# Projection weights on ScalarE's DMA queue, and the fourth lead tile's statistics ahead of the third's normalising

**Profiler page.** How to read it: one execution, slowest core, us unless ns; L and a number is a source line. 1 busy time by engine, 2 the same in 40 slices (tenths; PEclk the granted TensorE clock), 3 DMA queues, 4 the chain that set the end, 5 groups by cost and what they waited for, 6 DMA issues and landing times.

```text
span 243.5 us, 4552 instructions; the slowest of 8 cores (242.2 to 243.5 us)
## 1 busy us (share of the span) xinstructions
PE 222.7 (91%) x1610; PEld 180.5 (74%) x1610; DVE 206.9 (85%) x352; ACT 194.1 (80%) x333; POOL 146.9 (60%) x133
## 2 busy tenths in 40 slices
PE   5879889899887998899999998978899999999995
PEld 5847787678886998899988997966764445555574
DVE  2468997799999999999999999999965899899431
ACT  2338999999996699999999999995559778965420
POOL 3022689995583595999999999997576000031010
PEclk9999999999999999999999999999999999999999
DMA  6998900001206438950000000000000000001111
GB/s 125 258 324 253 288 23 4 1 5 61 114 1 207 140 109 249 285 223 0 3 3 0 3 0 0 3 0 0 3 1 4 0 0 0 3 0 43 43 45 45
DMA packets 4672, 17.47 MB, mean 72 GB/s; under 512 B 1237, under 2 KB 1493, under 8 KB 2986
## 3 DMA queue, kind: packets, MB, share of 16 engines
q1 hardware_dynamic: 4650, 17.18, 23.0%
HBM read 16.09 MB, written 1.09 MB: 71 GB/s over the span
## 4 chain that ended last, share of the span: by engine, by line
PE 49%; POOL 5%; DVE 5%; issue 1%; DVEq 0%; POOLq 0%
PE y L1108 11%; PE aux L1156 10%; PE y L1012 9%; PE aux L981 4%; PE dbu L981 4%; POOL pp L572 3%; PE aux L989 3%; DVE hh L1372 3%; PE y L1139 2%; POOL ut L572 2%; PE dbu L989 2%; PE dbu L1156 1%; PE dbu L329 1%; DVE ut L1372 1%; PE y L999 1%
## 5 line engine op out<-in xcount | busy, mean ns | idle before, releaser
L572 POOL TENSOR_TENSOR pp<-hh,cb 128x1024 f32<-128x1024 f32 (+2 forms) x24 | 50.7, 2128 | 5.9 <-DVE hh L1372 3.8
L690 ACT ACTIVATE w<-delta,neg_a 128x512 f32<-128x512 f32 x64 | 43.2, 707 | 0.4 <-DVE hh L1372 0.4
L981 PE MATMUL dbu<-bs,dut 128*128 128x128 f32 x256 | 32.4, 277 | 2.6 <-DVE w L1348 2.1
L981 PEld LDWEIGHTS dbu<-bs,dut 128*128 128x128 f32 x256 | 30.5, 192 | 4.9 <-issue 3.3
L690 ACT ACTIVATE w<-dsum,neg_a 128x512 f32<-128x512 f32 x48 | 31.4, 710 | 0.0
L710 ACT ACTIVATE bs<-dut,bt 128x512 f32<-128x512 f32 x44 | 30.9, 708 | 0.0
L1108 PE MATMUL y<-w,delta 128*128 128x512 f16 x128 | 28.9, 379 | 0.8 <-DVE delta L1431 0.8
L1012 PE MATMUL y<-ident,pp 128*128 128x128 f32 x172 | 26.7, 277 | 2.6 <-POOL pp L572 2.5
L1372 DVE TENSOR_TENSOR_SCAN hh<-w,hst,aux 128x512 f32<-128x512 f32 (+1 forms) x26 | 28.5, 1135 | 0.0
L1156 PE MATMUL aux<-w,cb 128*128 128x512 f16 (+1 forms) x128 | 26.8, 352 | 0.0
L1372 DVE TENSOR_TENSOR_SCAN hh<-w,hst,dbu 128x512 f32<-128x512 f32 (+1 forms) x22 | 24.7, 1163 | 0.3
(11 more groups left out here) (189 smaller groups left out, 504.6 us busy)
## 6 DMA issues: line engine op xcount, KB each, us to landing
cb<-in_w_pieces SPq DMA_DIRECT2D x4, 1024.0 KB, 10.6
cb<-c_dram SPq DMA_DIRECT2D x4, 1024.0 KB, 5.9
xl<-in_x_lead SPq DMA_DIRECT2D x4, 256.0 KB, 4.3
xo<-in_x_own SPq DMA_DIRECT2D x2, 512.0 KB, 9.7
hh<-b_dram SPq DMA_DIRECT2D x1, 1024.0 KB, 8.7
work_lead<-in_w_pieces SPq DMA_DIRECT2D x1, 1024.0 KB, 6.9
dsum<-in_w_pieces SPq DMA_DIRECT2D x1, 1024.0 KB, 10.8
xl<-in_w_pieces SPq DMA_DIRECT2D x1, 1024.0 KB, 13.8
```

Of the source, the lines that this page charges most:

```text
L572: nc.gpsimd.tensor_tensor(out, state, rows, ALU.mult).then_inc(prod_pool, 1)
L690: nc.scalar.activation(da[:, g % DA], source, ACT.Exp, scale=neg_a[:, a, n:n + 1]).then_inc(exp_ready, 1)
L981: i = nc.tensor.matmul(fill[bank_of(f)][:, t * P:(t + 1) * P], dut[:, c, t, a * P:(a + 1) * P], lead_dg[:, j, t] if c == LEAD else dg[j][: ...
```

**Timings so far.**

- Time, median of 3 runs: 245.31 us (245.16 to 245.37)
- Profiled execution, its own time: 245.27 us
- Its span (slowest core; the others 242.2 to 243.3): 243.5 us
- Busy: TensorE, VectorE, ScalarE, GpSimd: 91%, 85%, 80%, 60%
- Issues of the four lead tiles on SyncE: 0.72 to 2.52 us
- Issue of `wx`, of `wdt`, of its bias: at 2.56, 3.04, 3.61 us
- Issues of the two pairs of own tiles: from 4.14 us
- Issue to landing, `wx`: 7.8 us
- Issue to landing, own rows (median of two): 9.7 us

**Reference program.**

```python
x = L0_attn_x                                   # (4, 1024, 512) f32
x = x + mamba(_layernorm(x), W_xproj, W_dt, b_dt, A_log, D_param)
x = x + ffn(_layernorm(x), w_fc, w_proj)        # two ternary-weight linears with gelu between

def mamba(x, W_xproj, W_dt, b_dt, A_log, D_param):
    x_dbl = einsum('bld,ed->ble', x, W_xproj)   # 64 + 16 + 16 columns: dlt, Bm, Cm
    delta = softplus(einsum('blr,dr->bld', dlt, W_dt) + b_dt)
    h[t] = exp(delta[t] * A) * h[t-1] + delta[t] * Bm[t] * x[t]    # 16 states per channel
    y[t] = sum_n h[t, n] * Cm[t, n]
    return y + x * D_param
```

**Patch.** Three loads (`wx`, `wdt` and its bias) are issued by ScalarE at the start of its program, the last two behind the same wait on `id_ready`, instead of by SyncE between lead and own rows. On VectorE, the statistics of the lead tiles 2 and 3 and their aggregation now come before the normalising of tile 2.

```diff
 @block.sync
                 for t in range(NT):
                     sp.dma_start(xl[:, t], x_lead_t[:, t]).then_inc(xl_in[t], 16)
-                sp.dma_start(wx[:, :, :], wx_t.rearrange("(a p) e -> p a e", p=P)).then_inc(wx_in, 16)
-                sp.wait_ge(id_ready, 4)
-                sp.dma_start(wdt[0:R, :], wdt_t).then_inc(w_in, 16)
-                sp.dma_start(wdt[ONE:ONE + 1, :], b_dt).then_inc(w_in, 16)
                 for p in range(PAIRS):
                     sp.dma_start(xo[:, 2 * p:2 * p + 2], x_own_t[:, 2 * p:2 * p + 2]).then_inc(xo_in[p], 16)
 @block.scalar
+                act.dma_start(wx[:, :, :], wx_t.rearrange("(a p) e -> p a e", p=P)).then_inc(wx_in, 16)
                 nc.scalar.preload_act_table_set("natural_log_exp_and_others")
+                act.wait_ge(id_ready, 4)
+                act.dma_start(wdt[0:R, :], wdt_t).then_inc(w_in, 16)
+                act.dma_start(wdt[ONE:ONE + 1, :], b_dt).then_inc(w_in, 16)
                 act.wait_ge(const_ready, 5)
                 rstd(0)
 @block.vector
                 for t in (2, 3):
                     stats(LEAD, t)
                     aggregate(t - 1)
+                for t in (2, 3):
                     normalise(LEAD, t)
                 for t in range(NT):
                     stats(OWN, t)
```

**After the run.** New time over old: 1.0176, so slower.

The changed kernel takes 249.53 us (median of 4 runs, 249.07 to 250.01) beside 245.24 us for the kernel before (245.02 to 245.37). The ratio is 1.0176, 95% interval 1.0155 to 1.0197: 4.3 us slower.

The account below looks back on a forecast made before the run. The prediction took a relay between TensorE and ScalarE to bound the first 20 us. Its terms summed to 0, with a few tenths for altered transfers, giving 245.3 us, range 244.5 to 246.2.

Parts of the forecast that it names:

- A relay between TensorE and ScalarE bounds the first 20 us: First 20 us: the TensorE-ScalarE relay sets the time, and neither half of the change shortens it.
- Lead rows that arrive sooner would gain nothing: First two lead tiles: normalised by 6.92 us, while TensorE's warm-up lasts until 7.97 us, so no gain.
- The fourth tile's earlier normalising falls into slack: Fourth lead tile: normalised about 1.4 us sooner, but its transposes start only at 13.56 us, so no gain.
- Own rows that land sooner save nothing: Own rows: land about 1.6 us sooner, but their normalising was already done 0.82 us before VectorE could go on.
- The sum is 0, with a few tenths for altered transfers: Whole kernel: all gains come to 0, leaving only a few tenths for altered transfers.
- strongest way to a loss: Fourth lead tile: competing small weight packets land it 1.5 us later, the relay slips 0.8 us, giving 246.1 us.

Follow-up runs that it names:

- the first four experiments: Against the kernel before: VectorE's new order alone, 245.35 us; against the changed kernel: VectorE's old order, 249.1; wx behind lead rows, 245.35; own rows awaiting wx, 249.17.

**Why the prediction was wrong.**

The main cause, stated outright: the projection weights (`wx`), 192 KB in 512 packets of 384 bytes, were moved from behind the lead rows to beside them, and this made the second lead tile late, up to 8.65 us where that core had 4.71. With the weights alone put back behind the lead rows, everything else of the change kept, the kernel took 245.35 us beside 245.36 us for the kernel before; with the changed kernel's own rows held back until the weights had landed, it still took 249.17.

- "A relay between TensorE and ScalarE bounds the first 20 us" (each lead tile is transposed on the one and evacuated by the other, up to the projection's result `dc`): right, the measured shift went through it nearly one for one. On the slowest core `dc` was evacuated 5.45 us later and the span grew by 5.4 us.
- "Lead rows that arrive sooner would gain nothing": never in question, since the second lead tile came later on every core. The reverse was not asked. The kernel before had about 1 us between the first two tiles' normalising (done at 6.92 us on core 0) and the end of the warm-up (7.97 us), and a tile that is late by more takes TensorE with it: on core 0 the second tile's statistics came 1.60 us later and the first transposes 0.36 us. The forecast named these two times and did not put the margin between them against the new competitor. Nor did every core have it: on core 1 the warm-up ended at 6.90 us and the normalising ran from 6.36 to 7.36, so that there any lateness went straight into the relay, and 3.94 us of the second tile's became 3.94 us of TensorE's.
- "The fourth tile's earlier normalising falls into slack": right. With VectorE's new order alone and all loads as before the kernel took 245.35 us, ratio 0.9995 (0.9979 to 1.0011), and with the new loads but the old order the loss was there all the same, 249.1 us.
- "Own rows that land sooner save nothing": right. With the weights back on SyncE's queue and the own rows still issued sooner, the time was that of before.
- "The sum is 0, with a few tenths for altered transfers": this is the step that failed. The term for altered transfers measured 4.3 us. The forecast named the mechanism as its strongest way to a loss, small packets competing with the lead rows, but priced it on the fourth tile, with 1.5 us of lateness and 0.8 us of cost. It was the second tile that counted, because statistics of the first two are aggregated together and open the relay; it came 3.94 us late on the slowest core. The margins were also read on one core, although the metric is the slowest of eight: the first transposes moved by 0.3 us on one core and by 3.9 on another.
- Not foreseen: the late tile left TensorE idle for 3.95 us, and its granted clock fell to 0.50 (1.2 GHz) until 16 us. On the slowest core that cost 1.50 of its 5.45 us; a core that kept its clock lost 2.6 us by late rows alone.

How the packets did it: from 3 to 5 us on that core the weights' queue moved 342 packets and SyncE's queue, with the lead rows, 85, or 0.16 MB where it had moved 0.52 MB before. With the same bytes in 128 packets of 1,536 bytes SyncE's queue moved 0.52 MB again there, and the kernel took 246.45 us. From 3 to 4 us that queue was held back on every core, to 0.02 to 0.21 MB from 0.20 to 0.35; from 4 to 5 us four cores recovered (0.23 to 0.32 MB) and the other four, one of each neighbouring pair, did not (0.06 to 0.16 MB). These four are the ones that lost most. The Trainium skill, "DMA: Bandwidth & Descriptors", section "Queues, rings and completion order", says that each DMA engine takes turns between its queues packet by packet, a packet holding several descriptors. The trace agrees that both queues advance together, but not in a fixed mix: on that core 271 small packets to 136 of SyncE's queue from 2 to 3.5 us, 342 to 85 from 3 to 5.

What stays open: whether the number of the packets or their small size does the harm, since the packed layout changed both; whether the weights would do it on a second queue when issued later, or on SyncE's own queue ahead of the lead rows, since putting them back changed queue and place together; and why one core of each neighbouring pair is hit hard and the other much less. The pairing suggests something that two neighbours share, and that the core which is ahead keeps its lead; no run took the neighbours apart, so this is not shown either way. By 8 us SyncE's queue had moved 1.00 MB on the slowest core, nearly the 1.05 MB of all four lead tiles, while the second tile still had not landed. This suggests that a few of the 16 DMA engines lag behind the others, but the trace does not tell the engines apart, so this too is not shown.

**What to carry to other kernels.**

A second DMA queue was no second path here (0.16 MB on the first where it had moved 0.52): moving a load to another engine's queue takes away the order that kept it behind something more urgent, so ask what it will now run beside, and put scattered small rows behind the load that opens the critical path, or lay them out in longer runs. When a load is moved, find the first consumer whose margin it eats, on every core, and price the lateness from there: here it was the second tile, with about 1 us to spare on one core and none on another, not the fourth. And count what a starved TensorE does next: on the three cores that idled longest its clock fell to half.

**What the runs showed of the hardware that was not expected.**

- A transfer of 192 KB beside the lead rows' 1,024 KB made the second tile's statistics start 3.94 us later on the slowest core; packed in runs four times as long it cost the kernel 1.1 us instead of 4.3.
- The lateness strikes one of two neighbouring cores, and not always the same: in four executions of the changed kernel the longer neighbour was 1.4 to 4.4 us longer than the other. With the weights in 1,536-byte packets neighbours differ by 2.1 us at most, and by 1.3 where no clock fell.
- TensorE's granted clock fell to 0.50 on the cores that idled longest before their first transposes, 3.95 us (core 1), 2.69 us (core 5) and 2.77 us (core 6); on core 2 it stayed at 1.00 with 2.03 us.
- Of the 19 executions of the kernel before that were measured beside the first four experiments, one took 247.1 us, with core 7 at 245.3 us and a mean clock of 0.993 there; the others took 244.61 to 245.61 us. No trace of it was kept, so its cause is not shown.
